# Mixture-of-experts stage: down product as six split matmuls, its weights split by GpSimd, attention weights split by ScalarE and VectorE in later tiles, send waits and output store moved

### What is the reference?

```python
top_val, top_idx = lax.top_k(probs, TOP_K)            # 8 of 64 experts a token
...                                                   # secondary experts may be rerouted
flat_e = rerouted.reshape(-1)
order = jnp.argsort(flat_e)
tok = order // TOP_K
xs = x[tok]
gu = lax.ragged_dot(xs, jnp.swapaxes(gate_up_proj, 1, 2), group_sizes)   # 512 -> 2 x 192
gate, up = jnp.split(gu, 2, axis=-1)
hact = jax.nn.silu(gate) * up
y = lax.ragged_dot(hact, jnp.swapaxes(down_proj, 1, 2), group_sizes)     # 192 -> 512
out = jnp.zeros_like(x).at[tok].add(y * w[:, None])
```

### What does the change do?

The diff, cut to its core:

```diff
-EARLY, FLYING = 26, 2
+EARLY, FLYING, PACED = 26, 2, 104
 def send(pool, m, n):
-    wait(pool, m.sent[n % FLYING], 16 * (n // FLYING))
+    if n < PACED:
+        wait(pool, m.sent[n % FLYING], 16 * (n // FLYING))
...
             def expert(e4, slot, first=False, last=False):
-                load_down(e, slot)
                 pool_waits(pool, c, raw_loaded[slot], e4 * 16 + 16)
                 pool.tensor_copy(flat(w_gu[0]), raw_gu[slot][:, :]).then_inc(gu_high, 1)
                 pool_waits(pool, c, gu_high, e + 1)
                 pool.tensor_tensor(out=flat(w_gu[1]), ...).then_inc(gu_ready, 1)
+                pool_waits(pool, c, dn_loaded[slot], e4 * 16 + 16)
+                pool.tensor_copy(flat(w_dn[0]), raw_dn[:, slot, :]).then_inc(dn_high, 1)
                 if not last:
                     pool_waits(pool, c, gu_ready, e + 1)
                     load_raw(e + WS, slot)
-                pool.wait_ge(dn_loaded[slot], e4 * 16 + 16).then_inc(dn_ready, 1)
+                pool_waits(pool, c, dn_high, e + 1)
+                pool.tensor_tensor(out=flat(w_dn[1]), in0=raw_dn[:, slot, :], in1=flat(w_dn[0]),
+                                   op=ALU.subtract).then_inc(dn_ready, 1)
+                if not last:
+                    pool_waits(pool, c, dn_ready, e + 1)
+                    load_down(e + WS, slot)
...
             for slot in range(WS):
                 load_raw(slot, slot)
+                load_down(slot, slot)
+            pool.wait_ge(first_low, 1).then_inc(gu_high, 1)
+            pool.wait_ge(gu_high, 1).then_inc(gu_ready, 1)
+            load_raw(WS, 0)
+            pool.wait_ge(first_low, 2).then_inc(dn_high, 1)
+            pool.wait_ge(dn_high, 1).then_inc(dn_ready, 1)
+            load_down(WS, 0)
...                                              (the four split_heads calls are gone)
@@ PE, down
                 for k in range(2):
-                    mm = pe.matmul(ps_o[par][:, :], hid_t[par][:, k, :], w_dn[:, ds1(slot), k, :]...)
+                    for x, w in ((0, 0), (0, 1), (1, 0)):
+                        mm = pe.matmul(ps_o[par][:, :], hid_t[par][x][:, k, :], w_dn[w][:, ds1(slot), k, :]...)
@@ PE, loop
                     turn_hidden(i, par)
+                    turn_rows(i + 2, j + 1, par)
                     gate_up(i + 1, 1 - par, of_tile[par + 1], slots[par + 1])
-                    turn_rows(i + 2, j + 1, par)
                     down(i, par, of_tile[par], slots[par])
@@ ACT
+            act.activation(of_slot(w_gu[0], 0), raw_gu[0][:, :], ACT.Copy).then_inc(first_high, 1)
+            act.activation(of_slot(w_dn[0], 0), raw_dn[:, 0, :], ACT.Copy).then_inc(first_high, 1)
...
+                    high_hidden(i, par)
+                    keep_rows(i + 2, par)
                     silu(i + 1, 1 - par)
-                    keep_rows(i + 2, par)
...
+            def high_heads(n):
+                act.wait_ge(aw_loaded[n % 2], n // 2 * 16 + 16)
+                wait(act, aw_stored, n * 16)
+                act.activation(out_w[:, :, 0, :], raw_heads(n), ACT.Copy).then_inc(aw_high, 1)
@@ DVE
+                    low_rows(i + 2, par)
                     hidden(i + 1, 1 - par)
-                    low_rows(i + 2, par)
                     keep_out(i, j, par)
-                    keep_hidden(i + 1, 1 - par)
+                    low_hidden(i + 1, 1 - par)
...
+            def low_heads(n):
+                dve.wait_ge(aw_high, n + 1)
+                dve.tensor_tensor(out=out_w[:, :, 1, :], in0=raw_heads(n), in1=out_w[:, :, 0, :], op=ALU.subtract)
@@ feed_forward
+            for t in range(NT):
+                sp.wait_ge(y_added, t + 1)
+                sp.dma_start(out[t * P:(t + 1) * P, :], c.X[:, t, :]).then_inc(stored, 16)
```

More of the change, by code:

```diff
@@ L1314, in experts @@
         hid = [p.sb(f"hid{i}", [P, FI]) for i in range(2)]
-        hid_t = [p.sb(f"hid_t{i}", [FI // 2, 2, P]) for i in range(2)]
+        hid_t = [(p.sb(f"hid_t_high{i}", [FI // 2, 2, P], F32R), p.sb(f"hid_t_low{i}", [FI // 2, 2, P], F32R))
+                 for i in range(2)]
         y = [p.sb(f"y{i}", [P, DM]) for i in range(2)]
@@ L1362, in pairs @@
         def pairs(eng):
-            return eng.value_load(m.table[0:1, T_PAIRS:T_PAIRS + 1], min_val=NE // 2, max_val=MAXT // 2)
+            return eng.value_load(m.table[0:1, T_PAIRS:T_PAIRS + 1], min_val=MINT // 2, max_val=MAXT // 2)
         @block.gpsimd
@@ L1423, in _ @@
-            J = NE // WS // 2
-            load_heads("w_q", 0)
+                pool_waits(pool, c, dn_high, e + 1)
[4 more added lines that the diff above has]
+                    load_down(e + WS, slot)
             for slot in range(WS):
                 load_raw(slot, slot)
-            for slot in range(WS):
+                load_down(slot, slot)
@@ L1428, in _ @@
+            pool.wait_ge(first_low, 1).then_inc(gu_high, 1)
[4 more added lines that the diff above has]
+            load_down(WS, 0)
+            for slot in range(1, WS):
                 expert(0, slot, first=True)
-            split_heads("w_q", 0, 0, ("w_q", 1))
-            with pool.Fori(1, J - 1) as e4:
+            with pool.Fori(1, NE // WS - 1) as e4:
@@ L1431, in _ @@
                 for slot in range(WS):
                     expert(e4, slot)
-                split_heads("w_q", e4, e4, ("w_q", e4 + 1))
             for slot in range(WS):
-                expert(J - 1, slot)
-            split_heads("w_q", J - 1, J - 1, ("w_o", 0))
-            with pool.Fori(J, 2 * J - 1) as e4:
-                for slot in range(WS):
-                    expert(e4, slot)
-                split_heads("w_o", e4 - J, e4, ("w_o", e4 - J + 1))
-            for slot in range(WS):
-                expert(2 * J - 1, slot, last=True)
@@ L1443, in _ @@
-            split_heads("w_o", J - 1, 2 * J - 1, None)
-            pool.wait_ge(aw_stored, 32 * 2 * J)
+                expert(NE // WS - 1, slot, last=True)
         @block.sync
@@ L1552, in keep_rows, with high_hidden @@
                                ACT.Copy).then_inc(rows_high, 1)
+            def high_hidden(i, par):
+                act.wait_ge(hid_turned, i + 3)
+                act.wait_ge(out_made, i + 1)
+                act.activation(hid_t[par][0][:, :, :].rearrange("p k l -> p (k l)"), ps_h[par][:, :],
+                               ACT.Copy).then_inc(hid_t_high, 1)
             def silu(i, par):
@@ L1615, in both @@
                     i = j * 2 + par
+                    high_hidden(i, par)
+                    keep_rows(i + 2, par)
                     silu(i + 1, 1 - par)
-                    keep_rows(i + 2, par)
+                    if also and j < AHEAD:
+                        ternary(j, par)
                     if also:
-                        ternary(j, par)
-            for j in range(AHEAD):
+                        head_weights(j, par)
+            for j in range(STATIC):
                 both(j, True)
-            store_ff(2 * NC - 1)
-            with act.Fori(AHEAD, np) as j:
+            with act.Fori(STATIC, np) as j:
                 both(j, False)
+            high_hidden(np * 2, 0)
             for i in range(2):
                 act.wait_ge(tern_stored[i], NC * 16)
+            act.wait_ge(aw_stored, HEADS * 16)
         @block.vector
@@ L1698, in both @@
                     i = j * 2 + par
+                    low_rows(i + 2, par)
                     hidden(i + 1, 1 - par)
-                    low_rows(i + 2, par)
                     keep_out(i, j, par)
-                    keep_hidden(i + 1, 1 - par)
-                    if also:
+                    low_hidden(i + 1, 1 - par)
+                    if also and j < AHEAD:
                         ternary(j, par)
-            for j in range(AHEAD):
+                    if also and j >= AHEAD and par == 1 and (j - AHEAD) % 2 == 0:
+                        low_heads((j - AHEAD) // 2)
+            for j in range(STATIC):
                 both(j, True)
-            with dve.Fori(AHEAD, np) as j:
+            with dve.Fori(STATIC, np) as j:
                 both(j, False)
@@ L2356, in _, with feed_forward @@
                 add(NPP - 1, 1, t, last_banks[t])
-def feed_forward(nc, c, m):
+def feed_forward(nc, c, m, out):
     with ExitStack() as ctx:
```

121 lines of the change are left out of this document (71 added, 50 removed).

### What did one profiled run look like?

The page is one execution under the profiler, slowest core; times in us unless marked ns, Lnnn a source line. Parts: engine busy times, 40 slices in busy tenths (PEclk is TensorE's granted clock), DMA queues, the critical chain, the costliest instruction groups (busy, mean ns, idle before and its releaser), DMA issues. The chain is left out here.

```text
span 2837.6 us, 42365 instructions
## 1 busy us (share of the span) xinstructions
PE 2485.7 (88%) x11365; PEld 1766.0 (62%) x11366; DVE 1863.6 (66%) x3083; ACT 1280.9 (45%) x2516; POOL 1542.7 (54%) x1262
## 2 busy tenths in 40 slices
PE   6898987679793899999999937999999999999797
PEld 2333432267572677777777725778778777877553
DVE  6999999868462346654444456776775776565596
ACT  4566664343562333321222204555555555555385
POOL 2656565432555667676666545655664764444122
PEclk8999999979896899999999967999999999999899
DMA  6989898735675999987777654543444443332101
GB/s 201 289 271 296 267 295 270 218 138 197 237 271 198 334 339 315 342 287 257 265 264 247 204 170 141 180 140 125 158 138 135 159 156 112 123 115 90 60 1 60
DMA packets 271500, 572.10 MB, mean 202 GB/s; under 512 B 26993, under 2 KB 92657, under 8 KB 270593
## 3 DMA queue, kind: packets, MB, share of 16 engines
q1 hardware_dynamic: 218080, 381.54, 40.8%
q0 software_dynamic: 44032, 167.80, 17.6%
q10 hardware_dynamic: 9248, 21.11, 2.2%
HBM read 361.69 MB, written 208.67 MB: 201 GB/s over the span
## 5 line engine op out<-in xcount | busy, mean ns | idle before, releaser
L625 POOL TENSOR_TENSOR b_u<-du,bc 128x1024 f32<-128x1024 f32 x128 | 301.0, 2352 | 214.6 <-DVE c_state L699 111.7
L451 PE MATMUL ps_y<-c_state,ident 128*128 128x512 f32 x512 | 253.6, 622 | 89.0 <-DVE c_state L699 89.0
L2004 ACT ACTIVATE prob<-ps_s,neg,q_rs 128x512 f32<-128x512 f32 x256 | 197.0, 774 | 265.0 <-DVE neg L2194 265.0
L690 DVE TENSOR_TENSOR_SCAN state<-ps_decay,b_u 128x1024 f32<-128x1024 f32 x128 | 292.7, 2287 | 14.6 <-POOL b_u L625 2.3
L1521 PE MATMUL ps_o<-w_dn,hid_t 96*128 x632 | 297.5, 593 | 0.0
L1557 ACT ACTIVATE silu_g<-ps_gu 128x192 f32<-128x192 f32 x159 | 52.5, 330 | 530.1 <-PE ps_gu L1502 530.1
L2098 POOL TENSOR_SCALAR prob<-prob,rden 128x512 f32<-128x512 f32 x256 | 174.7, 692 | 199.9 <-DVE rden L2202 199.9
L451 PEld LDWEIGHTS ps_y<-c_state,ident 128*128 128x128 f32 x512 | 92.9, 194 | 233.6 <-DVE c_state L699 143.8
L1502 PE MATMUL ps_gu<-w_gu_high,rows_t_high 128*128 (+1 forms) x636 | 228.4, 359 | 9.7 <-POOL w_gu_low L1387 8.0
L1387 POOL TENSOR_TENSOR w_gu_low<-raw_gu,w_gu_high 128x1536 fp32r<-128x1536 f32 x64 | 223.8, 3497 | 11.7 <-POOL w_gu_high L1385 11.7
L523 ACT ACTIVATE ps_decay<-delta,a_neg 128x511 f32<-128x511 f32 x256 | 165.6, 681 | 142.2 <-DVE state L690 141.2
(11 more groups left out here) (349 smaller groups left out, 6051.8 us busy)
## 6 DMA issues: line engine op xcount, KB each, us to landing
bc<-bc_dram SPq DMA_DIRECT2D x128, 512.0 KB
raw_gu<-in_gate_up POOLq DMA_DIRECT2D x64, 768.0 KB, 6.0
rows<-rows_dram SPq DMA_DIRECT2D x160, 256.0 KB, 4.8
y_dram<-y SPq DMA_DIRECT2D x158, 256.0 KB, 4.4
rows_dram<-zeros SPq DMA_DIRECT2D x46, 768.0 KB
w_q<-wq_dram SPq DMA_DIRECT2D x64, 512.0 KB, 3.7
w_o<-wo_dram SPq DMA_DIRECT2D x16, 2048.0 KB, 9.6
w_dn<-in_down POOLq DMA_DIRECT2D x64, 384.0 KB, 6.4
```

Source lines behind the costliest of these rows:

```text
L451: mm = pe.matmul(ps_y[e][:, :], c.ident[:, :], c_state[:, q % 2, g, :], start=False, stop=False)
L625: pool.tensor_tensor(out=b_u[:, q % 2, :, :], in0=slot(du, n).rearrange("p (a l) -> p a l", a=1).broadcast_to([P, G, SEQ]), in1=bc[:, g % ...
L690: dve.tensor_tensor_scan(state[:, q % 2, :], decay[q % 2][:, :], b_u[:, q % 2, :, :].rearrange("p g l -> p (g l)"), 0.0, ALU.mult, ALU.add ...
L2004: act.activation(prob[:, qt, :], ps_s[qt % 2][:, :], ACT.Exp, scale=q_rs[:, k % 2, qt:qt + 1], bias=neg[:, qt:qt + 1], accum_out=den[:, qt ...
```

### How fast was the old version?

| what | before |
|---|---|
| median of 3 runs | 2829.26 us |
| the profiled execution | 2839.08 us |
| its span, first to last instruction | 2837.6 us |
| PE busy, of the span | 2485.7 us, 88% |
| POOL busy, of the span | 1542.7 us, 54% |
| experts stage, first instruction to the next stage's | 920 to 1659 us |

### What happened to the run time?

New time over old: 0.9934, so faster.

The changed kernel takes 2813.5 us (median of 5 runs, 2808.0 to 2818.5) beside 2830.3 us for the kernel before (5 runs): a ratio of 0.9934, 95% interval 0.9919 to 0.9948. That is 17 us less, where 35 were forecast. The profiled execution took 2816.0 us, its span is 2814.4.

A forecast was written before the change was run, and what follows sets the result against it. PE was taken to bound the experts stage before the change and POOL after it; stage 19, sends 7 and store 9 us sum to 35, giving 2794 us from the median of 2829.3, range 2768 to 2822.

The forecast's parts named there:

- the stage: Experts stage: PE's last down product was to end at 1635.5 instead of 1654.6, 19 us gained.
- a rule for this: How total time follows POOL's time per expert in the experts stage: 2776 us at 10.7, 2821 at 11.45.
- Sends: Sends of rows 104 to 127 before the experts stage, unwaited and 1.27 us apart: 7 us gained, bounds 0 and 8.
- Store: Program's end, 15 of 16 output tiles leaving under the last layer: 9 us gained, bounds 8 and 10.
- PE's tile: Experts stage, one tile on PE: 4.13 us instead of 4.48, from six down matmuls taking 1.37 in place of 1.72.
- POOL becomes the bound: Experts stage: POOL's 11.0 us an expert exceeds PE's 10.2, so PE loses its lead and waits for gu_ready.
- POOL's expert at 11.0 us: Experts stage: POOL's casts, subtractions, loads and gaps 10.44 us plus 0.55 for the table; bounds 10.7 and 12.1; chance 0.60.
- the first rival: Experts stage: PE stays the bound if POOL's expert costs 10.2 us or less; 60 us gained there, 2753; chance 0.09.
- No exclusion between DVE and POOL: Experts stage: DVE's 16 subtractions run beside POOL without either waiting the other out, as read from state space; nothing added.
- My rival for this (2815): Experts stage: DVE and POOL exclude each other, 16 subtractions of 1.3 us stopping POOL, 21 us; 2815; chance 0.06.
- only named in a rival: Falling clock, named within the case that POOL hides nothing or is otherwise dearer than 11.6 us an expert; chance 0.17.
- The signs named beforehand: Trace marks: experts-stage busy shares, waits and end, down products at 0.23, sends 1.27 apart, span ending 4 us after last addition.

The follow-up runs named there:

- Experiment 1: Kernel before with only the edits at both ends: last 24 sends without waits, output stored tile by tile; 2814.2 us, ratio 0.993.
- experiment 3: Changed kernel with the old order within a tile on PE, ACT and DVE, split down product kept; 2816.7 us, ratio 0.9946.
- experiment 2: Changed kernel with each store of y in SP's queue moved behind the load of rows that followed it; 2811.6 us, ratio 0.9927.
- experiment 6: Changed kernel with POOL's load of the previous expert's down weights moved between the next expert's gate-up cast and subtraction; 2809.5 us, ratio 0.9908.
- the two of 8: Changed kernel without DVE's 16 subtractions for W_q and W_o: 2810.0 us; changed kernel without DVE's 32 ternary clip and rounding operations: 2809.8 us.
- kernel 7: Changed kernel with POOL's down-weight load between the next expert's cast and subtraction, and SP's row loads ahead of the store; 2801.0 us, ratio 0.9880.
- kernel 7 with the 48 operations out: Kernel 7 without DVE's 16 subtractions for W_q and W_o and its 32 ternary clip and rounding operations; 2779.6 us, ratio 0.9809.

### Why was the prediction right, and where it was wrong?

The direction and the range held (2813 in 2768 to 2822). The forecast was 19 us too low, and the two ends are not to blame. The term that was mis-sized is the stage: 19 us of gain in the sum, none measured. The prediction has a rule for this: at 11.45 us for POOL's expert it gives 2821, so at the measured 11.3 it gives 2812. That agreement is in part luck, since the 11.3 holds waits of POOL for PE, and PE waited for POOL for 8.6 us only.

**Sends: right.** 7 forecast, 7.6 measured, with the clean-up at 11.16 as before. **Store: right.** 9 forecast, 10.6 measured, a little over its upper bound of 10. Experiment 1 has both, 20 us by its ratio (15 to 24).

**The stage: wrong by 28 us in the profiled execution, by about 19 in the medians.** The last down product was to end 715.4 us behind POOL's first load of the stage and ended after 743.6. Before, counted from the first load of an expert's weights, it was 733.4. Of the 28, the start took 1 us more than forecast, POOL from its first cast to its end 25, and PE behind POOL's end 2.

- *PE's tile:* 4.13 forecast, 4.15 in the trace and 4.21 as the median. The total is right, its working is not: experiment 3 shows that the order of the transposes makes the 0.3 us, which I had priced at nothing because I counted one change between fp32 and fp32r a tile in either order. With the split down product the old order has two such changes each way; but most of the time stands at a change that the kernel before made without it, so how the order costs it stays open.
- *POOL becomes the bound:* right in part. With less work for POOL the time falls by 12 us and `w_gu_low` is no longer waited for. But POOL is not the bound alone: PE waits longer for the rows (18.3 us) than for POOL (8.6), and POOL itself waits 12.4 us for PE.
- *POOL's expert at 11.0 us:* 11.3 measured. (Where the prediction sets 9.5 us against the first rival, the recorded durations are those of four operations, not five, and two loads.) Its parts are instructive: the gap of the table 0.50 (0.55 taken), the load of gate-up hidden (taken), the gap before the other load 0.73 (0.74 taken). From POOL's first cast to its end I had 684 us; it took 709. The ledger is 22 us of the exclusion and 12 of waits for a slot that PE had not freed; the remaining minus 9 is the difference, for parts that came out shorter than priced.
- *No exclusion between DVE and POOL:* **this step was wrong, and its evidence was in the trace that I read.** I took it from minimum, median and maximum of two lines. A median says nothing on what happens in an overlap. The timelines of the kernel before do:

```profile
218.58 2.09 DVE L699 TENSOR_TENSOR c_state<-state,bc 128x1024 f32<-128x1024 f32 x1
```

```profile
217.23 2.36 POOL L625 TENSOR_TENSOR b_u<-du,bc 128x1024 f32<-128x1024 f32 x1 [2.07 <-DMA bc<-bc_dram]
```

POOL ends at 219.59, and DVE ends at 220.67, 1.08 behind it. Of the 128 DVE operations of this line 118 overlap with one of POOL's, and in each of them DVE's duration is its overlap plus 1.08 us (1.078 to 1.086). The Trainium skill, "SBUF — State Buffer", section "SBUF: two separate sides", says that the pair of ports is locked for a whole instruction by whichever of the two starts first, also for one-input operations of VectorE in a mode that uses both ports. I wrote that the trace does not agree; it does, in state space, in the ternary operations of before and in those of after (that these are in such a mode no view tells; the turns that they take fit it). My rival for this (2815) priced only the new subtractions, as 16 stops of POOL, 21 us; they cost POOL 12.0. That its number lies nearest to the measured one is luck. What the chip showed is wider: the ternary operations, there before too, had stood beside a POOL with idle time, and now stood beside POOL as a limit.
- *SP's queue: not priced at all.* The change turns the rows of a tile before the `y` of the tile before is made, so the wait for `y` comes to hold up the load. I looked at what the moved steps do on PE, ACT and DVE, not at who waits for them in the queue that also brings the rows. That is 18 us of waits; experiment 2 takes 12 of them away and gains 2 us, because POOL is close behind.
- *The clock:* only named in a rival. The forecast kept PE at 1.00 although it made PE wait. By the estimate above some 15 us of the stage lie there, in this one execution.

These causes cannot be summed one by one, since PE, POOL, the rows and DVE stand within a few per cent of each other and each removal was partly taken up by the next. The four single removals (experiments 2, 6 and the two of 8) give 2, 7, 7 and 4 us by their ratios, 20 in all, while all of them together (kernel 7 with the 48 operations out) give 35. Two of the four also take work away. How much of what the stage fell short belongs to each cause alone stays open for that reason.

**The signs named beforehand.** The sends and the down matmuls at 0.23 came as said, and the end of the span 2.7 us behind the last addition instead of 4. POOL was to be busy above 90% and is at 85 between 1000 and 1500, and the stage ends 28 us later than its sign, counted from its start. PE idles 5 to 6%, as said, but "PE waits in the stage for something that is not POOL" was my own mark of being wrong, and it was met.

### What carries over to other kernels?

When a bound is removed and the next engine is within some 8% of it, look at every queue that feeds the old bound before summing a gain: here the time went to the queue that loads the rows, to a lock between two other engines and, as it seems, to the clock, none of which a table of busy shares shows. Whether two engines exclude each other is read from one pair of timelines, by whether the later one ends a fixed time behind the other, never from a median of durations. And a short instruction of an engine with room can hold up the critical one for the length of its neighbour's longest instruction.

### What did the runs show of the hardware?

- DVE operations of 1024 columns from SBUF to SBUF and POOL's operations take turns as whole instructions: 0.68 us became up to 3.48, POOL's cast of 1.04 up to 2.20, its subtraction of 3.46 up to 4.89. DVE operations with one operand in PSUM (`rows_t_low` and `y`, 0.68 to 0.69) never changed. In experiment 6 DVE waited for two POOL instructions in a row in 22 of the 32 ternary operations (2.09 to 2.98 us); in the changed kernel it never did, and POOL's cast waited instead, though the same two instructions follow each other there without a gap. What decides between the two was not found.
- The same PE instructions take 4.48 us a tile with the fp32 transposes in two groups between fp32r matmuls, and 4.21 with them in one group. The reason is open.
- A pause of PE of 2 us in a stage in which it is otherwise 95% busy was followed, 1.6 us after it had resumed, by 3.4 us at 1.2 GHz. Eight falls of the clock stood behind pauses of 1.6 to 3.3 us, while three pauses of 1.8 to 2.0 us had none behind them.
- Of POOL's reading of the table 0.50 us stood bare. Before the load of gate-up weights, behind a cast of 1.04 us, POOL had no idle time; before the other load, whose data POOL had just made, it had 0.73 us.
